# Dense groups of a four-layer graph kernel spread over its passes, a static order recomputed, and two biases added by one-row products

## What was changed

The plan's lengths are replaced by others (a core of them is shown), each part's end is put off by a lag that depends on its engine, and the hop between engines is shortened. The input gather of dense group d now waits in the plan for the gather of link group ng + 6 * ng * d // nd, with ng = 50 and nd = 49. The GpSimd addition `xb` goes; the biases `b_s` and the combined `bc` are added by TensorE products of a row of ones and the bias row, in the same bank, ahead of the products of p = 3 (`tab`) and p = 5 (`wp`). The store of the rows then waits for the norm.

```diff
-    HOP = 0.12
+    HOP = 0.05
+    LAG = {"T": 0.16, "S": 0.1, "V": 0.08, "G": 0.0, "Y": 0.0}
...
-            end[x] = s + length + landing
+            end[x] = s + length + landing + self.LAG[e]
...
-        add(("G", "xin", d), 5.2, [spots, ("T", "x0", d - 2), ("T", "x1", d - 2)], landing=2.5)
+        add(("G", "xin", d), 5.2, [spots, ("G", "gather", ng + 6 * ng * d // nd), ("T", "x0", d - 2), ("T", "x1", d - 2)], landing=2.5)
...
-            add(("T", "w1", d), 1.85, [("S", "xt0", d), ("S", "xt1", d)], h=c, bank="ring", emptied=[("S", f"rx{c}", d), ("V", f"h{c}", d)])
+            add(("T", "w1", d), 1.73, [("S", "xt0", d), ("S", "xt1", d)], h=c, bank="ring", emptied=[("S", f"rx{c}", d), ("V", f"h{c}", d)])
...
-                    put(("T", f"hop{k}", q), 0.6 if p < 3 else 1.1, into + behind)
+                    put(("T", f"hop{k}", q), (0.9, 0.43, 0.43, 0.87)[p], into + behind)
...
-                put(("T", "spr", q), 1.8 if p == HOPS else 1.0, here("Vmax", "Sselm"), bank="ring", emptied=here("Vspr"))
+                put(("T", "spr", q), {4: 2.48, 5: 0.82, 6: 1.5}[p], here("Vmax", "Sselm"), bank="ring", emptied=here("Vspr"))
...
-                if p < 5:
-                    put(("G", "xb", q), 2.5, here("Ttp0", "Ttp1"))
-                put(("Y", "xst", q), 0.35, here("Snorm" if p == 5 else "Gxb"), landing=3.0)
+                put(("Y", "xst", q), 0.35, here("Snorm"), landing=3.0)
...
-        def half_product(eng, name, q, h, rows_t, w, width=FEAT):
+        def half_product(eng, name, q, h, rows_t, w, width=FEAT, bias=None):
...
             for k in (2 * h, 2 * h + 1):
                 here = o[:, (k % 2) * width:(k % 2 + 1) * width]
+                if bias is not None:
+                    T.matmul(here, one_row[:], bias[0:1, :], start=True, stop=False)
                 for c in range(2):
-                    i = T.matmul(here, rows_t[:, c, k * P:(k + 1) * P], w[:, c, :], start=(c == 0), stop=(c == 1))
+                    i = T.matmul(here, rows_t[:, c, k * P:(k + 1) * P], w[:, c, :], start=(c == 0 and bias is None), stop=(c == 1))
...
-                    half_product(eng, name, q, h, rows_t, ws)
+                    half_product(eng, name, q, h, rows_t, ws, bias=bs)
...
-                    m = T.matmul(here, zt[:, k * P:(k + 1) * P], wp[:], start=True, stop=True)
+                    T.matmul(here, one_row[:], bc[0:1, :], start=True, stop=False)
+                    m = T.matmul(here, zt[:, k * P:(k + 1) * P], wp[:], start=False, stop=True)
...
-            V.tensor_tensor(br[:], br[:], bs_raw[:], ALU.add)
...
-            elif name == "xb":
-                eng.wait_ge(at("l_ln"), ln_of(q) + 1)
-                eng.wait_ge(at("t_fill"), max(fill_no["tp0", q], fill_no["tp1", q]) + 1)
-                G.tensor_tensor(res_of(q), res_of(q), over((bs_c if p == 3 else bc)[:], K), ALU.add).then_inc(at("l_xb"), 1)
...
-                    eng.wait_ge(at("l_xb"), q - stop_a + 1)
+                    eng.wait_ge(at("l_ln"), ln_of(q) + 1)
```

More of the change, by code:

```diff
@@ L135, in run, with dense_parts @@
         return order, {bank: [(x, self.parts[x][5][-1]) for x in parts] for bank, parts in filled.items()}
-def dense_parts(plan, nd):
+def dense_parts(plan, nd, ng):
     late = {"x": -0.6, "xt": -0.6, "w1": 0.0, "rx": 0.1, "h": 0.1, "w2": 0.2, "ux": 0.0, "nr": 0.0, "yb": 0.0, "mo": 0.0, "root": -0.5, "ratio": -0.4, "sums": -0.5,
@@ L153, in dense_parts @@
     for t in range(-1, nd + 5):
-        add(("V", "sums", t), 0.8, [("S", "sq21", t - 2), ("V", "bq1", t - 2), ("V", "ratio", t - 1), ("S", "sq3", t - 3), ("S", "sqn", t - 4), ("S", "squ", t - 5), ("S", "root", t - 2),
+        add(("V", "sums", t), 0.74, [("S", "sq21", t - 2), ("V", "bq1", t - 2), ("V", "ratio", t - 1), ("S", "sq3", t - 3), ("S", "sqn", t - 4), ("S", "squ", t - 5), ("S", "root", t - 2),
                                     ("V", "t31", t - 4), ("V", "hd1", t - 5), ("V", "ratio", t - 2), ready])
-        add(("S", "root", t), 0.5, [("V", "sums", t), ("V", "mo", t - 1)])
@@ L157, in dense_parts @@
-        add(("V", "ratio", t), 1.0, [("S", "root", t), ("V", "ud", t - 6), ("V", "mo", t - 1), ("S", "ln", t - 7)])
-        add(("V", "mo", t), 0.8, [("V", "bny1", t), ("V", "ratio", t), ("V", "ta1", t - 2)])
+        add(("S", "root", t), 0.38, [("V", "sums", t), ("V", "mo", t - 1)])
+        add(("V", "ratio", t), 0.93, [("S", "root", t), ("V", "ud", t - 6), ("V", "mo", t - 1), ("S", "ln", t - 7)])
+        add(("V", "mo", t), 0.7, [("V", "bny1", t), ("V", "ratio", t), ("V", "ta1", t - 2)])
@@ L183, in dense_parts @@
[L183 to L188, removed]
+            add(("T", "x", d), 0.44, [("G", "xin", d), ready], h=c, bank="ring", emptied=[("S", f"xt{c}", d)])
@@ new lines, in dense_parts @@
+            add(("S", "xt", d), 0.48, [("T", f"x{c}", d), ("T", "w21", d - 2), ("V", "yb", d - 2)], h=c)
+            add(("T", "w1", d), 1.73, [("S", "xt0", d), ("S", "xt1", d)], h=c, bank="ring", emptied=[("S", f"rx{c}", d), ("V", f"h{c}", d)])
+            add(("S", "rx", d), 0.58, [("T", f"w1{c}", d), ("V", "yb", d - 2)], h=c)
+            add(("V", "h", d), 0.66, [("S", f"rx{c}", d)], h=c)
+            add(("T", "w2", d), 1.73, [("V", "h0", d), ("V", "h1", d)], h=c, bank="ring", emptied=[("V", f"ux{c}", d)])
@@ new lines, in dense_parts @@
+            add(("V", "ux", d), 0.61, [("T", f"w2{c}", d), ("T", "l11", d - 2), ("T", "l21", d - 2), ("T", "y1r1", d - 2)], h=c)
+            add(("S", "nr", d), 0.62, [("V", f"ux{c}", d), ("T", "w21", d)], h=c)
+            add(("T", "y1r", d), 0.44, [("V", "yb", d)], h=c, bank="ring", emptied=[("V", f"bny{c}", d)])
+            add(("V", "bny", d), 0.67, [("T", f"y1r{c}", d), ("V", "mo", d - 1)], h=c)
+            add(("T", "l1", d), 1.73, [("V", "yb", d)], h=c, bank="ring", emptied=[("V", f"bq{c}", d), ("S", f"sq2{c}", d)])
@@ new lines, in dense_parts @@
+            add(("V", "bq", d), 0.07, [("T", f"l1{c}", d), ("V", "sums", d + 1)], h=c)
+            add(("S", "sq2", d), 0.72, [("V", f"bq{c}", d), ("V", "sums", d + 1)], h=c)
+            add(("T", "l2", d), 1.73, [("V", "yb", d)], h=c, bank="ring", emptied=[("V", f"ta{c}", d)])
+            add(("V", "ta", d), 0.79, [("T", f"l2{c}", d), ("V", "ratio", d + 1), ("V", "ud", d - 3)], h=c)
+            add(("V", "t3", d), 0.79, [("V", f"ta{c}", d), ("V", "ratio", d + 2)], h=c)
+            add(("T", "t3t", d), 0.44, [("V", "t30", d), ("V", "t31", d)], h=c, bank="ring", emptied=[("S", f"t3t{c}", d)])
@@ new lines, in dense_parts @@
+            add(("S", "t3t", d), 0.48, [("T", f"t3t{c}", d), ("T", "l31", d - 1)], h=c)
+            add(("T", "l3", d), 1.73, [("S", "t3t0", d), ("S", "t3t1", d)], h=c, bank="ring", emptied=[("V", f"hd{c}", d)])
+            add(("V", "hd", d), 0.79, [("T", f"l3{c}", d), ("V", "ratio", d + 3), ("G", "dst", d - 3)], h=c)
+            add(("S", "rl", d), 0.81, [("V", f"hd{c}", d)], h=c)
+        add(("V", "yb", d), 2.65, [("S", "nr0", d), ("S", "nr1", d)])
+        add(("S", "sq3", d), 1.61, [("V", "t30", d), ("V", "t31", d), ("V", "sums", d + 2)])
@@ L189, in dense_parts @@
+        add(("S", "sqn", d), 1.61, [("S", "rl0", d), ("S", "rl1", d), ("V", "sums", d + 3)])
+        add(("V", "ud", d), 1.66, [("V", "ratio", d + 4), ("S", "rl0", d), ("S", "rl1", d), ("S", "sqn", d)])
+        add(("S", "squ", d), 1.98, [("V", "ud", d)])
+        add(("S", "ln", d), 1.98, [("V", "ratio", d + 5)])
         add(("G", "dst", d), 5.2, [("S", "ln", d)], landing=2.5)
@@ L258, in schedule @@
     chunk = {p: ("T", "hop3") if p < HOPS else ("T", "agg3") for p in range(7)}
-    dense_parts(plan, nd)
+    dense_parts(plan, nd, ng)
     def emptied(q, bank):
@@ L305, in schedule @@
                 b = ring("s8", q)
-                put(("V", "sel", q), 1.37, here("Yrec") + [("V", "owncols", 0)] + gone(b, {0: [("Y", "s8st"), ("S", "sel")]}))
+                put(("V", "sel", q), 1.24, here("Yrec") + [("V", "owncols", 0)] + gone(b, {0: [("Y", "s8st"), ("S", "sel")]}))
                 put(("Y", "s8st", q), 0.35, here("Vsel"), landing=3.0)
@@ L315, in schedule @@
             b = ring("sf", q)
-            put(("S", "sel", q), 0.61, ready + prior("Ssel") + gone(b, {x: [chunk[x]] for x in range(7)}))
+            put(("S", "sel", q), 0.52, ready + prior("Ssel") + gone(b, {x: [chunk[x]] for x in range(7)}))
             if p >= 3:
@@ L335, in schedule @@
                     if p < 3:
-                        put(("V", f"sum{h}", q), 0.69, held[h] + here("Gown" if p == 0 else "Yown") + room)
-                        put(("S", f"mean{h}", q), 0.8, here(f"Vsum{h}"))
+                        put(("V", f"sum{h}", q), 0.61, held[h] + here("Gown" if p == 0 else "Yown") + room)
+                        put(("S", f"mean{h}", q), 0.81, here(f"Vsum{h}"))
                     else:
-                        put(("V", f"x1a{h}", q), 0.96, held[h] + here("Yxo") + room)
+                        put(("V", f"x1a{h}", q), 0.79, held[h] + here("Yxo") + room)
```

(112 more changed lines are left out.)

46 lines of the change are left out of this document (4 added, 42 removed).

## The program it belongs to

```python
edge_index = jnp.stack([src, dst])
x = _layernorm(x + hypergraph_conv_twice_prelu(x, edge_index, W1, b1, W2, b2, a))   # L0
x = _layernorm(x + gatv2(x, src, dst, W_s, b_s, W_r, b_r, a_w, a_b))                # L1, 8 heads of 32
x = _layernorm(x + gat_project(x, edge_index, W, att_src, att_dst, bias, Wp, bp))   # L2, 4 heads of 32
x = _layernorm(x + gat_l2norm(x, edge_index, W, att_src, att_dst, bias))            # L3, 4 heads of 64

# L1: sent_proj = nodes @ W_s + b_s, the messages are gathered from it
# L2: out = (sum of alpha * h[src]) + bias; return out @ Wp + bp
```

## Baseline

| | |
|---|---|
| time, median of 3 runs | 6213.22 us (6186.3 to 6218.61) |
| the profiled execution's own time | 6228.13 us |
| its span in the trace | 6225.8 us |
| busy: TensorE, VectorE, GpSimd, ScalarE | 4442.9, 3875.6, 3411.6, 3050.6 us |
| mean granted TensorE clock | 0.804 |
| mean DMA traffic over the span | 145 GB/s |

### Its profile

How to read it: one execution, slowest core, us unless ns; L and a number is a source line. 1 busy time by engine, 2 the same in 40 slices (tenths; PEclk the granted TensorE clock), 3 DMA queues, 4 the chain that set the end, 5 groups by cost and what they waited for, 6 DMA issues and landing times. The chain is left out here.

```text
span 6225.8 us, 78807 instructions
## 1 busy us (share of the span) xinstructions
PE 4442.9 (71%) x19370; PEld 3239.4 (52%) x19370; DVE 3875.6 (62%) x10667; ACT 3050.6 (49%) x8955; POOL 3411.6 (55%) x2982
## 2 busy tenths in 40 slices
PE   0244336668988778888888889888878888655554
PEld 0111113435655556667766667666667777544343
DVE  8422112224555556788877678877777777587886
ACT  0133223334567666666655455555545445355555
POOL 1566764543346555666664565666543334266775
PEclk9555558889999899999999888888889989755555
DMA  1466532223345454555543444444334444344443
GB/s 37 156 235 233 181 113 92 95 85 123 109 138 172 155 163 165 179 177 171 175 163 128 145 160 161 159 156 160 120 118 147 146 146 147 116 150 147 149 148 100
DMA packets 360218, 905.76 MB, mean 145 GB/s; under 512 B 69943, under 2 KB 144159, under 8 KB 359770
## 3 DMA queue, kind: packets, MB, share of 16 engines
q1 hardware_dynamic: 249578, 626.47, 29.2%
q0 software_dynamic: 110192, 274.25, 14.8%
HBM read 565.74 MB, written 340.13 MB: 146 GB/s over the span
## 5 line engine op out<-in xcount | busy, mean ns | idle before, releaser
L1059 PE MATMUL psum<-got,sf 128*128 128x256 f32 x1600 | 642.8, 490 | 686.9 <-issue 447.2
L2310 POOL DMA_INDIRECT got<-hop,end_i x600 | 633.8, 1056 | 719.0 <-PE psum L1059 453.6
L2310 POOL DMA_INDIRECT got<-tab,end_i x600 | 688.1, 1147 | 395.4 <-PE psum L1168 228.2
L1059 PEld LDWEIGHTS psum<-got,sf 128*128 128x128 f32 x1600 | 322.4, 229 | 963.6 <-issue 766.6
L1168 PE MATMUL psum<-got,sf 128*128 128x264 f32 (+2 forms) x1200 | 482.3, 493 | 381.5 <-DVE got L2035 284.3
L1316 ACT COPY got<-psum 1x256 f32<-1x256 f32 x796 | 282.1, 354 | 648.1 <-remote 332.0
L1168 PEld LDWEIGHTS psum<-got,sf 128*128 128x128 f32 x1200 | 242.1, 244 | 503.0 <-DVE got L2035 336.8
L1961 DVE TENSOR_TENSOR res<-psum,own 128x512 f32<-128x512 f32 x300 | 206.3, 688 | 427.9 <-remote 167.2
L1302 ACT CAST sf<-s 128x512 f32<-128x512 uint8 x350 | 215.0, 615 | 501.5 <-DVE s L1950 215.3
L1206 ACT ACTIVATE squares<-res,l_sv 128x256 f32<-128x256 f32 x600 | 297.2, 496 | 244.2 <-DVE l_sv L1936 207.4
L1354 ACT ACTIVATE res<-res,l_mo 128x256 f32<-128x256 f32 x600 | 310.6, 588 | 130.5 <-DVE l_mo L1924 130.3
(11 more groups left out here) (508 smaller groups left out, 12977.0 us busy)
## 6 DMA issues: line engine op xcount, KB each, us to landing
own<-hop SPq DMA_DIRECT2D x150, 512.0 KB
x_t<-res SPq DMA_DIRECT2D x150, 512.0 KB
xo<-x_t SPq DMA_DIRECT2D x150, 512.0 KB
hop<-res SPq DMA_DIRECT2D x100, 512.0 KB
tab<-tab SPq DMA_DIRECT2D x50, 536.0 KB
own<-tab SPq DMA_DIRECT2D x50, 536.0 KB
r_t<-rec_b SPq DMA_DIRECT2D x50, 528.0 KB
rec_b<-r_t SPq DMA_DIRECT2D x50, 528.0 KB
```

Of the source, the lines that this page charges most:

```text
L1059: T.matmul(o, sf_of(q)[:, k * P:(k + 1) * P], got_of(q)[:, k * FEAT:(k + 1) * FEAT], start=(p < 3), stop=True).then_inc(at("l_agg"), 1)
L2310: eng.indirect_dma_start(out=dst, out_offset=None, in_=table, in_offset=bass.IndirectOffsetOnAxis(ap=idx, axis=0), bounds_check=rows_ - 1, ...
```

## Forecast, written ahead of the run

The bound was taken to differ by pass, with TensorE busy in the middle passes and VectorE in the last. Terms -180 - 30 + 10 + 110 + 40 + 20 - 110 = -140 gave about 6070 us, range 5890 to 6270.

## Timing with the edit

New time over old: 1.016, so slower.

The changed kernel takes 6299.79 us (median of 10 runs, 6281.03 to 6347.67), the kernel before 6211.4 us (10 runs, 6166.6 to 6219.89). The ratio is 1.016, with a 95% interval of 1.0131 to 1.0188: clear of the noise it is slower, by less than the 2% up to which two times count as the same, where faster was forecast; and it lies above the stated range. The profiled execution has a span of 6307.0 us and a mean granted clock of 0.813.

What follows compares the result with a forecast made beforehand.

Steps and rivals of the forecast that it cites:

- one-row bias products: In p = 3, TensorE products adding the bias: at most 0.46 us each, four to a link group, 92 us a pass.
- Fewer dense groups and relief for VectorE and GpSimd in p = 3: Fourth pass: about four dense groups fewer, 85 us, against 92 us of products; with GpSimd's bias addition gone, 30 us less.
- 10 more were counted: Fifth pass, p = 4: claimed to change by 10 us more, with no reason given.
- The forecast of 110 us more: Sixth pass, p = 5: about five more dense groups and the bias products on a busy TensorE, 110 us more.
- The last pass: Eight dense groups cost up to 170 us, but a higher TensorE clock may shorten hand-offs with VectorE: 40 us more.
- the drain: End of the last pass: finishing the last dense groups adds 20 us.
- the order with new lengths: Order from measured lengths, and a second pass (p = 1) starting its dense groups earlier: may give 110 us.
- 180 were counted: Third pass, p = 2: loses 10 dense groups, up to 215 us of TensorE; 180 us less, as gathers and carries keep a floor.
- The rival named: Last pass keeps the low clock, eight groups add 300 us, the order gives nothing: near 6440 us; chance of slower 0.21.

## Review

### Why the prediction was wrong

**The main cause, mis-sized.** The kernel became 1.6% slower because of the one-row bias products in two of its seven passes, p = 3 and p = 5: with them taken out alone, and the bias added by GpSimd again, the rest of the change (the dense groups spread over the passes, and the new plan lengths) took 0.984 of before (0.980 to 0.988), and put alone into the kernel before they took 1.037 of it. The prediction priced such a product at most as a plain one of 256 columns, 0.46 us, four to a link group of 512 rows, 92 us in each of the two passes. A plain product of 128 rows does cost that: made of 128 equal rows, it takes 0.43 us. A product of one row takes 0.62, and makes the 128-row product behind it dearer by up to 0.2 us as well. Half a group's product of p = 3 took 3.28 us with two of them and 1.73 without, so 0.78 us for each, 155 us a pass where 92 were counted. In the trace the weight load, which among products of equal rows starts 0.22 us ahead of its product, starts together with it, after 0.33 us of idle time. With 128 rows in place of one, and nothing else changed, the kernel took 6062.7 us, 0.985 of before, the same within the intervals as without the products. What counts is not that the rows differ: 96 rows were as cheap as 128, 64 rows as dear as one (one run, with 64 rows in p = 3 and 96 in p = 5). The Trainium skill, TensorEngine Tiling (Array Packing), Key Properties, says that "Changing tiling mode (not just tile) drains the TensorE", and under Tiling Modes it lists modes of 128, 64 and 32 rows. These runs fit that, if a plain product of at most 64 rows falls into another mode, which no run shows by itself. The price here is 0.69 us for four changes. The direct count is then 69 us a pass, 138 of the 193 us between 1.016 and 0.985 of 6211.4. The rest is shared by the granted clock of p = 5 and by an order planned with 2.16 us for a half that took 3.28; the two were not tried apart.

The trace of before held the sign of it. In p = 4 products of 8 rows alternate there with products of 128, each only 16 columns wide; its timeline of TensorE and its weight loads:

```profile
3805.63 0.29 PEld L1157 LDWEIGHTS psum<-ident,lgt 8*128 8x128 f32 x2
3805.63 0.39 PE L1157 MATMUL psum<-ident,lgt 8*128 8x16 f32 x2
3805.95 0.30 PEld L1156 LDWEIGHTS psum<-rec_b,sm 128*128 128x128 f32 x2
3805.95 0.40 PE L1156 MATMUL psum<-rec_b,sm 128*128 128x16 f32 x2
```

The weight load starts together with its product, and each product takes 0.32 us, where products of 128 rows and 128 columns in the same pass start 0.22 us apart (3822.11 to 3822.33).

**Fewer dense groups and relief for VectorE and GpSimd in p = 3.** The prediction took 85 us off p = 3 for its fewer dense groups (512 rows without links each, which fill gaps), added 92 for the products and still came out at 30 us less, so it counted some 37 for GpSimd's addition that goes. The pass grew by 85 us; TensorE was its fullest engine (897 of 1047 us before, 1024 of 1132 after). The 85 for the dense groups failed too: with five fewer of them, the new lengths and the bias still on GpSimd the pass took 1030 us, 17 less than before, and with the spread alone, on the old lengths, 982, 65 less. The relief was not the error: 128-row products in place of GpSimd's addition took the pass from 1030 to 1045 us, 15 more where 92 less 37 were counted. It came in p = 4 too, where the prediction counted none: GpSimd's addition goes there and no product takes its place. With the addition p = 4 took 1095 us, without it 1040, and VectorE's busy time fell from 869 to 811 us over the same 2458 instructions. So p = 4 came out 30 us less in the changed kernel where 10 more were counted.

**p = 5, right in size for a wrong reason.** The forecast of 110 us more met 105, but it counted five more dense groups and plain products. With products of 128 rows the same pass took 883 us, 20 less than before, so its 110 were far too many for these; the changes of rows took 125 us, of which 69 are the direct count and the rest is shared by the granted clock, which stood at 0.87 with one row and 0.94 with 128. How much the clock alone took was not tried apart.

**The last pass.** By the forecast it was to rise by 40 us, and 20 for the drain, since a busier TensorE would win a higher clock. It rose by 154. The clock did rise, from 0.51 to 0.68, and the wait of TensorE's `agg` products for VectorE fell; these rows are waits in the last pass, before and after, with the total in us, the number and the longest:

```profile
PE psum L1168 <- DVE got L2035: 260.2, 71, 6.3
```

```profile
PE psum L1171 <- DVE got L2039: 174.2, 81, 8.3
```

But the busy time of VectorE rose by 149 us (622 to 770), of ScalarE by 161 (437 to 598) and of GpSimd by 139 (546 to 685), and the pass by 154. The forecast had let the clock's gain pay for that work. Which engine sets this pass stays open: VectorE is the fullest, but in the trace's chain of work that ended last, the final 320 us of the changed kernel, GpSimd holds 92 us and VectorE 48, and most of another 97 us behind nothing that the profile shows lies next to GpSimd's pieces. No run took either's work away.

**What held.** By the forecast the order with new lengths was to give 110 us together with earlier dense groups in p = 1, and p = 1 fell by 104. The lengths did it, and not earlier groups, of which p = 1 then holds 6 where it held 8: p = 1 took 766 to 776 us in every kernel with the new lengths, spread or not, and 855 to 880 in every one with the old. But under the one-row products and without the spread the lengths gave nothing over the whole: with them the kernel took 1.0405 of before and with the old ones 1.0366, intervals that overlap. The spread alone was slower too, 1.012. Together, without the products, they reach 0.984; the new lengths alone, without products and spread, were not run. p = 2 fell by 132 us where 180 were counted: it kept 11 dense groups and not 8. Had the products cost what the sum gave them, the forecast would have stood, as with 128 rows: 0.985 of 6211.4 us is about 6120, within the range given. That would have been partly luck, for with 128 rows p = 5 came out 20 us below before where 110 more were counted, and the last pass 147 above where 60 were, and the two errors nearly cancel.

**The rival named.** The slower case in the prediction was a last pass that keeps the low clock, 300 us more. The clock rose, and the pass gained 154 us; with that alone the gains of p = 1, 2 and 4 (266 us together) would have left the kernel faster. The slower outcome needed the one-row products in p = 3 and 5, 190 us more.

### What to carry to other kernels

A bias through a row of ones is a matter of one more product only while the rows of that product lie in the same class as its neighbours': here 96 and 128 rows were cheap beside 128, and 1, 8 and 64 were dear. Fill the row of ones up to 128 equal rows, scaled by 1/128, and the move comes out even with GpSimd's addition (6062.7 us against 6057.2: 15 and 39 us more in p = 3 and 5, 55 less in p = 4); with one row it cost 3.1% of the kernel (1.016 against 0.985). And before moving work into a pass because TensorE looks half idle there, add up what the work asks of every engine: in the last pass VectorE, ScalarE and GpSimd each got 139 to 161 us more, and the moved work came back nearly one for one.

### What the runs showed of the hardware that was not expected

- A product of 256 fp32 columns with 1 or 64 rows between products of 128 rows took 0.62 us, and the ones after it up to 0.2 us more, against 0.43 with 96 or 128 rows, at the 2.4 GHz level of the clock (granted 0.94 over the pass). The weight load itself did not differ (a median of 184 ns with one row, 190 with 128); it was no longer started ahead.
- With one-row products the granted clock over p = 5 was 0.87, 0.80 and 0.74 in three kernels with 8, 3 and no dense groups there, where it was 0.89 to 0.94 in the kernels without them or with 96 or 128 rows, although TensorE counted as busy for a larger share of the pass (948 of 1008 us against 814 of 883). In p = 3 it did not fall (0.94 and 0.95).
- VectorE was busy 801 us in p = 3 and 869 in p = 4 while GpSimd added the bias there, and 722 and 811 without that addition, over 1708 and 1707 instructions in p = 3 and 2458 in p = 4 both times.
